# A graph network with mixture-of-experts layers: expert results scattered to token order, combining stages without identity matmuls

**Profile.** The page is one execution under the profiler, slowest core; times in us unless marked ns, Lnnn a source line. Parts: engine busy times, 40 slices in busy tenths (PEclk is TensorE's granted clock), DMA queues, the critical chain, the costliest instruction groups (busy, mean ns, idle before and its releaser), DMA issues. The chain is left out here.

```text
span 1740.3 us, 23009 instructions
## 1 busy us (share of the span) xinstructions
PE 1324.4 (76%) x6569; PEld 1017.3 (58%) x6570; DVE 815.2 (47%) x2315; ACT 398.6 (23%) x1007; POOL 765.0 (44%) x775
## 2 busy tenths in 40 slices
PE   1067888996992999683879897978670499999795
PEld 0056666665881787442768786867560266667442
DVE  7356666643565444244445454444374233333244
ACT  2123333334331333221111111111120022222121
POOL 1576676530354111672666665666067001001382
PEclk7579999998995999886899998989855699999755
DMA  6233232216224433343333332333294422111133
GB/s 150 97 104 86 80 92 84 76 46 174 69 66 116 131 108 97 90 117 89 91 87 88 89 88 82 89 83 94 72 320 123 116 66 66 60 61 57 53 101 91
DMA packets 122924, 167.49 MB, mean 96 GB/s; under 512 B 41334, under 2 KB 93511, under 8 KB 122812
## 3 DMA queue, kind: packets, MB, share of 16 engines
q0 software_dynamic: 52640, 101.02, 20.3%
q1 hardware_dynamic: 68343, 63.16, 12.3%
q10 hardware_dynamic: 1844, 2.12, 0.5%
HBM read 121.30 MB, written 45.34 MB: 96 GB/s over the span
## 5 line engine op out<-in xcount | busy, mean ns | idle before, releaser
L1062 POOL DMA_INDIRECT arena<-xn_dram,shared x270 | 262.9, 974 | 178.5 <-issue 70.2
L596 POOL DMA_INDIRECT arena<-xn_dram,shared x180 | 188.7, 1048 | 97.7 <-issue 46.9
L1975 POOL DMA_DIRECT2D slots_out<-shared x58 | 42.0, 723 | 386.2 <-DVE shared L1954 384.2
L1874 PE MATMUL bank<-arena,work 128*128 x464 | 174.1, 504 | 22.4 <-DVE work L1939 12.5
L1540 POOL DMA_INDIRECT slots_in<-tok,pos_in x100 | 122.6, 1226 | 152.5 <-DVE pos_in L1679 117.0
L1922 ACT ACTIVATE work<-bank,vecs 128x128 f32<-128x128 f32 x352 | 103.6, 366 | 336.3 <-PE bank L1881 336.2
L1888 PE MATMUL bank<-arena,work 128*128 x704 | 171.9, 381 | 0.5 <-DMA arena<-in_L_ffn_w_dram 0.5
L2025 POOL DMA_INDIRECT arena<-slots_out,pos x100 | 121.8, 1218 | 42.0 <-issue 39.9
L1153 PE MATMUL bank<-tok,arena 125*125 125x256 f32 x500 | 131.6, 405 | 4.3 <-issue 4.2
L1888 PEld LDWEIGHTS bank<-arena,work 128*128 128x128 f32 x704 | 124.7, 190 | 14.7 <-issue 2.6
L1132 PE MATMUL bank<-arena 128*125 128x256 f32 x540 | 130.7, 384 | 0.0
(11 more groups left out here) (305 smaller groups left out, 2391.4 us busy)
## 6 DMA issues: line engine op xcount, KB each, us to landing
arena<-in_L_ffn_w_dram SPq DMA_DIRECT2D x32, 512.0 KB
work<-slots_in SPq DMA_DIRECT2D x116, 128.0 KB
slots_out<-shared POOLq DMA_DIRECT2D x58, 256.0 KB
arena<-xn_dram,shared POOLq DMA_INDIRECT x450
arena<-in_L_ffn_w_dram SPq DMA_DIRECT2D x16, 256.0 KB
xn_dram<-xres SPq DMA_DIRECT2D x5, 625.0 KB
slots_in<-zero_rows SPq DMA_DIRECT2D x24, 128.0 KB
xres<-in_x_dram SPq DMA_DIRECT2D x5, 560.0 KB
```

The source lines that it names most:

```text
L596: nc.gpsimd.indirect_dma_start(out=rows16[:, slot, 0:2 * D], out_offset=None, in_=xn16_dram[:, :], in_offset=bass.IndirectOffsetOnAxis(ap= ...
L1062: nc.gpsimd.indirect_dma_start(out=ring[:, slot, :], out_offset=None, in_=xn_dram[:, :], in_offset=bass.IndirectOffsetOnAxis(ap=win_src[:, ...
L1874: last = nc.tensor.matmul(psum[w % S][:, 0:F], xT[:, w % S, c * 128:(c + 1) * 128], w1s[:, ds(experts[w] * (DC * F) + c * F, F)], start=(c ...
```

**Timings so far.**

| what | before |
|---|---|
| time, median of 3 runs (lowest, highest) | 1740.77 us (1739.93, 1745.04) |
| profiled execution: its time, its span | 1742.28 us, 1740.3 us |
| busy: PE, DVE, ACT, POOL | 76%, 47%, 23%, 44% |
| first expert stage, first combine | to 702 us, 702 to 800 us |
| second expert stage, second combine | to 1630 us, 1630 to 1740 us |
| period of a token tile in the second combine (L2044 at 1701.56 and 1704.91 us in the chain) | 3.35 us |
| DMA over the span, best of 40 slices | 96 GB/s, 320 GB/s |

**Task.**

```python
x = x + L0_gnn(layernorm(x))                    # x: 3125 tokens x 256
x = x + moe(layernorm(x), E=8,  F=256, gelu)    # top 2, out = tokens + sum of w*y
x = x + L1_gnn(layernorm(x))
x = x + moe_ln(layernorm(x), E=16, F=512, relu)

def moe_ln(x, ...):                             # the last stage ends in this
    topk_vals, topk_idx = jax.lax.top_k(x @ gate_w + gate_b, 2)
    topk_w = softmax(topk_vals)
    h = relu(x @ w1[e] + b1[e]);  y_e = h @ w2[e] + b2[e]
    y = x + sum_k topk_w[k] * y_e[topk_idx[k]]
    return layernorm(y) * gamma + beta
```

**Patch.**

- A token's row in `dispatch` carries two more numbers: its first row in the results (2 x token) and its second expert. The slots' places (`pos`) are no longer computed.
- `experts_stage`: VectorE works out the result row of each slot (first row + 1 if the tile's expert is the token's second; a spare row for padding), and GpSimd scatters each tile's results to `y_dram`, which is in token order. `tok` (layer 0) or beta (layer 1) is added to `xres` by GpSimd at the start of the stage.
- `combine`: SP loads `y_dram` in six parts. ScalarE scales the first rows, VectorE the second and adds the bias product from PSUM; GpSimd and VectorE add them to the total; ScalarE normalises by scale and shift; in layer 1 VectorE multiplies by gamma and GpSimd adds the residual. There are 8 batches where there were 6.

```diff
                         for k in range(2):
                             nc.gpsimd.indirect_dma_start(
                                 out=slots_in[:, :], out_offset=bass.IndirectOffsetOnAxis(ap=pos_in[:, t, k:k + 1], axis=0),
-                                in_=tok[:, t, :], in_offset=None).then_inc(s_sc, 16)
+                                in_=tok_t[:, t, :], in_offset=None).then_inc(s_sc, 16)
...
                     def xT_copy(i, w):
 
                         dve.wait_ge(s_xt, i * G + w + 2)
+                        dve.wait_ge(s_stored, i * (G // 2) + w // 2 + 1)
+                        pair = slice(w % S, w % S + 2)
+                        nc.vector.tensor_tensor(second[:, w // 2 % 2, :], xin[:, pair, D + 1], expert_of[:, ds(i * G + w, 2)], ALU.is_equal).then_inc(s_pay, 1)
+                        nc.vector.tensor_tensor(first_row[:, w // 2 % 2, :], xin[:, pair, D], spare_row[:, ds(i * G + w, 2)], ALU.min).then_inc(s_pay, 1)
+                        dve.wait_ge(s_pay, i * G + w + 2)
+                        last = nc.vector.tensor_tensor(y_row[:, w % G:w % G + 2], first_row[:, w // 2 % 2, :], second[:, w // 2 % 2, :], ALU.add)
+                        last.then_inc(s_ix, 1)
                         dve.wait_ge(s_h, i * G + w + 2)
                         nc.vector.tensor_copy(xT[:, w % S:w % S + 2, :],
                                               psum[4 + w % S // 2][:, :].rearrange("p (w d) -> p w d", w=2)).then_inc(s_xc, 1)
...
-                            dve.wait_ge(s_stored, i * (G // 2) + q + 1)
+                            dve.wait_ge(s_stored, 2 + i * (G // 2) + q + 1)
+                            dve.wait_ge(s_sum, 1)
                             nc.vector.tensor_copy(y_out[:, q % 2, :, :], psum[6 + q % 2][:, :].rearrange("p (w d) -> p w d", w=2)).then_inc(s_oc, 1)
 
...
+                    pool.iota(spare_row, [[128, MOST_TILES]], base=2 * N, channel_multiplier=1,
+                              allow_small_or_imprecise_dtypes=True).then_inc(s_spare, 1)
+                    pool.sem_inc(s_stored, 4)
+                    if layer == 0:
+                        pool.tensor_tensor(xres[:, :, :], xres[:, :, :], tok[:, :, :], ALU.add).then_inc(s_sum, 1)
+                    else:
+                        pool.wait_ge(s_gb, 32)
+                        pool.tensor_tensor(xres[:, :, :], xres[:, :, :], fbet_bc[0:P, :].unsqueeze(1).broadcast_to([P, T, D]), ALU.add).then_inc(s_sum, 1)
 
                     def body(i, experts, count, more):
                         for q in range(count // 2):
                             pool.wait_ge(s_oc, 2 + i * (G // 2) + q + 1)
                             pool.sem_inc(s_went, 1)
-                            pool.dma_start(slots_out[ds((i * (G // 2) + q) * 256, 256), :].rearrange("(w p) d -> p w d", w=2),
-                                           y_out[:, q % 2, :, :]).then_inc(s_yo[q % 2], 16)
+                            for w in range(2):
+                                nc.gpsimd.indirect_dma_start(
+                                    out=y_dram[:, :], out_offset=bass.IndirectOffsetOnAxis(ap=y_row[:, 2 * q + w:2 * q + w + 1], axis=0),
+                                    in_=y_out[:, q % 2, w, :], in_offset=None).then_inc(s_yo[q % 2], 16)
                             if q:
-                                pool.wait_ge(s_yo[(q - 1) % 2], (i * (G // 4) + (q - 1) // 2 + 1) * 16)
+                                pool.wait_ge(s_yo[(q - 1) % 2], (i * (G // 4) + (q - 1) // 2 + 1) * 32)
                                 pool.sem_inc(s_stored, 1)
...
-            NQ = 10
-            BATCH = [0, 5, 10, 15, 20, 23, T]
+            BATCH = [0, 3, 6, 9, 12, 15, 18, 21, 23, T]
             B = len(BATCH) - 1
+            LOAD = [0, 2, 6, 12, 18, 23, T]
             first = layer == 0
-            ygath = view(arena, 0, [NQ, D], P)
-            part = view(arena, NQ * D, [4, D], P)
...
+                    y_rows = y_dram[0:2 * N, :].rearrange("(t p k) d -> p t k d", p=P, k=2)
+                    for b in range(len(LOAD) - 1):
+                        for p0, p1 in ((0, 112), (112, P)):
+                            sp.dma_start(y_in[p0:p1, LOAD[b]:LOAD[b + 1], :, :], y_rows[p0:p1, LOAD[b]:LOAD[b + 1], :, :]).then_inc(s_y[b], 16)
...
-
-                    def first_rows(t):
-
-                        pe.wait_ge(s_part, t + 1)
-                        nc.tensor.matmul(psum[2 + t % 4][0:P, 0:D], ident[0:P, 0:P], part[:, t % 4, :], start=False, stop=True).then_inc(s_first, 1)
-
                     for t in range(T):
-                        if t >= 2:
-                            pe.wait_ge(s_cc, t - 1)
-                        nc.tensor.transpose(psum[t % 2][0:E, 0:P], comb[:, t, :], ident[0:P, 0:P]).then_inc(s_ct, 1)
+                        if t % 4 == 0:
+                            pe.wait_ge(s_cc, t // 4 + 1)
                         if t >= 4:
-                            pe.wait_ge(s_c, t - 3)
-
-                        to = psum[2 + t % 4][0:P, 0:D]
-                        nc.tensor.matmul(to, ident[0:P, 0:P], tok[:, t, :], start=True, stop=False)
-                        if first:
-                            nc.tensor.matmul(to, ident[0:P, 0:P], xres[:, t, :], start=False, stop=False)
-                        pe.wait_ge(s_cc, t + 1)
-                        nc.tensor.matmul(to, combT[0:E, t % 4, :], b2e, start=False, stop=False).then_inc(s_bb, 1)
-                        if t:
-                            first_rows(t - 1)
-                    first_rows(T - 1)
+                            pe.wait_ge(s_two, t - 3)
+                        nc.tensor.matmul(psum[2 + t % 4][0:P, 0:D], combT[0:E, t // 4 % 2, (t % 4) * P:(t % 4 + 1) * P], b2e,
...
+                    def normalise(t):
...
+                        nc.scalar.activation(tok[:, t, :], total[:, t, :], ACT.Identity, scale=rstd[:, t:t + 1],
+                                             bias=shift_v[:, t:t + 1]).then_inc(s_n if first else s_norm, 1)
...
+                def _(pool):
+                    def first_rows(t):
+                        pool.wait_ge(s_scaled, t + 1)
+                        pool.tensor_tensor(total[:, t, :], total[:, t, :], y_in[:, t, 0, :], ALU.add).then_inc(s_one, 1)
+
+                    def second_rows(t):
+                        if on_pool(t):
+                            pool.wait_ge(s_one, t + 1)
+                            pool.wait_ge(s_two, t + 1)
+                            pool.tensor_tensor(total[:, t, :], total[:, t, :], y_in[:, t, 1, :], ALU.add).then_inc(s_psum, 1)
+
+                    def residual(t):
+                        pool.wait_ge(s_gain, t + 1)
+                        pool.tensor_tensor(tok[:, t, :], tok[:, t, :], xres[:, t, :], ALU.add).then_inc(s_n, 1)
+
+                    BEHIND = 10
+                    first_rows(0)
+                    for t in range(T):
+                        if t + 1 < T:
+                            first_rows(t + 1)
+                        second_rows(t)
+                        if not first and t >= BEHIND:
+                            residual(t - BEHIND)
+                    if not first:
+                        for t in range(T - BEHIND, T):
+                            residual(t)
+                    def second_scaled(t):
+                        loaded(dve, t)
+                        dve.wait_ge(s_bb, t + 1)
+                        nc.vector.scalar_tensor_tensor(y_in[:, t, 1, :], y_in[:, t, 1, :], wts[:, t, 1:2], psum[2 + t % 4][0:P, 0:D],
+                                                       ALU.mult, ALU.add).then_inc(s_two, 1)
+
+                    def second_rows(t):
+                        if not on_pool(t):
+                            dve.wait_ge(s_one, t + 1)
+                            dve.wait_ge(s_two, t + 1)
+                            nc.vector.tensor_tensor(total[:, t, :], total[:, t, :], y_in[:, t, 1, :], ALU.add).then_inc(s_dsum, 1)
+
+                    def statistics(t):
+                        if on_pool(t):
+                            dve.wait_ge(s_psum, pool_sums(t))
+                        else:
+                            dve.wait_ge(s_dsum, dve_sums(t))
+                        nc.vector.bn_stats(st6[:, t, :], total[:, t, :]).then_inc(s_st, 1)
```

More of the change, by code:

```diff
@@ L2038, in _, with comb_transposes @@
                         last.then_inc(s_vt, 1)
+                    def comb_transposes(g):
+                        if g >= 2:
+                            pe.wait_ge(s_cc, g - 1)
+                        for t in range(4 * g, min(4 * g + 4, T)):
+                            last = nc.tensor.transpose(psum[g % 2][0:E, (t % 4) * P:(t % 4 + 1) * P], comb[:, t, :], ident[0:P, 0:P])
+                        last.then_inc(s_ct, 1)
+                    comb_transposes(0)
+                    comb_transposes(1)
@@ L2063, in _ @@
                 @block.scalar
                 def _(act):
[L2065 to L2074 removed]
+                    act.dma_start(b2e, b2).then_inc(s_b2, 16)
```

(71 more changed lines are left out.)

186 lines of the change are left out of this document (84 added, 102 removed).

**Forecast.** The prediction took TensorE and GpSimd together to bound each combining stage, with GpSimd the longest engine after the change. Its terms summed as 1741-88-10+14=1657 us, range 1632 to 1692.

**Effect.** Change in run time: -4.2%.

The changed kernel takes 1668.26 us (1655.97 to 1671.0, 9 runs) against 1740.48 us (10 runs): a ratio of 0.9575, with a 95% interval of 0.9551 to 0.9599. The forecast was 1657 us, 1632 to 1692.

A forecast was written before the change was run, and what follows sets the result against it.

The forecast's parts named there:

- TensorE and GpSimd together: Combining stages: both engines bound each; in the last TensorE is busy 75.6 of 83 us at half clock, GpSimd 61.6.
- 43 and 45 us less forecast: Two combines: 55 us in place of 98 and 65 in place of 110, 88 us less together.
- forecast stages of 55 and 65 us: First and last combine after the change: start, GpSimd's adds and tail, expected to take 55 and 65 us.
- 8 us to the first tile: Start of each combine: about 8 us until the first tile is in and scaled.
- 33 or 42 us of GpSimd adds: Combines, GpSimd as longest engine: 50 adds in the first, 63 in the last, at 661 ns each.
- 10 us of tail: End of each combine: about 10 us for statistics, normalising and the last store.
- 98 and 110 us: Combines before the change: first from about 702 to 800 us, last with its tail from 1630 to 1740.
- The 12 us for 58 pairs of expert tiles: Expert stages: 12 us charged over 58 pairs and two drains, for two scatters per pair and VectorE's index sums.
- The 10 us from beta: Second expert stage: beta add leaves VectorE, which waited 41.0 us for gamma and added for 6.8; frees about 10 us.
- The 2 us for wider rows in dispatch: Dispatch: rows made wider by the change were charged 2 us.
- The strongest way to a slower kernel: GpSimd and VectorE double expected combining times, each expert pair waits 2 us: about 1770 us; chance of slower 0.03.
- Forecast -84 us: Whole kernel: 88 us less from combines, 10 less from beta, 14 more for expert pairs and dispatch, from 1741 to 1657.

**Why the prediction was right in its sum, and which terms were off.**

**Main cause.** The saving comes from the two combining stages, 102.1 and 106.2 us before, 57.9 and 64.8 after, and most of it needs the whole rebuild, since three bounds lay close over each other there. For a token tile GpSimd issued two gathers in about 3.0 us, TensorE took 3.35 us of matmuls at half clock in the last stage, and under both lay TensorE's transpose of the combining weights, ScalarE's copy of it and the bias product that waits for the copy, one tile at a time. Of the 85.5 us that the two give, 77.1 lie between the statistics of the first and of the last token tile. The kernel before without the token and residual matmuls kept its time (0.9995); with plain loads in place of the gathers it took 0.992; with both, 0.9941, at 2.98 us for a tile; with the transposes also one tile ahead, 0.9825, at 2.50 us. From the other side, the changed kernel's 0.9575 became 0.9871 with identity matmuls put back and 1.0276 with the gathers put back (1723.94 and 1797.95 us); in the latter 32.7 us more pass ahead of the first tile's statistics in the two combines, as 16 gathers stand ahead of GpSimd's first add. The tail behind the last tile's statistics is a part of its own, 17.8 and 18.0 us before and 9.6 and 11.6 after: 14.5 us that none of the edits to the kernel before touched (17.8 to 18.1 us in all of them). Smaller batches and a normalising shared with ScalarE and GpSimd are the likely reason; no run puts them back.

**What bounds the combining stages: right as far as it went.** TensorE and GpSimd together was the reading. Leaving out the token and residual matmuls gave 0 and 2.8 us in the two combines, plain loads in place of the gathers 14.4 and 0.8. The reading lacked the round trip from TensorE over ScalarE and back. That did no harm to the sum, since the change transposes four tiles at once, so that the round trip no longer comes with every tile; where only the gathers and the token and residual matmuls were removed, the same reading gave 1680 to 1700 us, and the kernel took 1738.61.

**The combines after the change: 43 and 45 us less forecast, 44.2 and 41.3 measured.** Here several errors cancel. The forecast stages of 55 and 65 us are more than their own terms, which were 8 us to the first tile, 33 or 42 us of GpSimd adds and 10 us of tail: 51 and 60. They measured 57.9 and 64.8. The stages before were taken as 98 and 110 us, 702 to 800 and 1630 to 1740; by their first instructions they run from 705.2 to 807.3 and from 1634.1 to 1740.3, 102.1 and 106.2. The 4 us too few in one and too many in the other do no harm to the sum. For the first combine 33 us of GpSimd adds were forecast, and 33.8 measured; for the tails 10 us each, and 9.6 and 11.6 measured. The 8 us until the first tile is added were 14.4 in the first combine (713.34 to 727.71 us), for ScalarE's first work there is a copy of the weights that TensorE transposes, and TensorE waits for weights and bias of the next layer until 722.98 us. In the last combine the first add came after 5 us, but GpSimd then waited for loads up to 1612 us, 18 us into the stage, with the DMA at 244 GB/s. The 63 adds of GpSimd there were forecast at 42 us and took 49.4, 769 to 809 ns each in place of 661, where VectorE's instructions with two operands in SBUF run beside them; in the first combine, where VectorE has hardly any, they took 677 ns.

**The 12 us for 58 pairs of expert tiles: right in size, wrong in place.** They were charged for two scatters of a pair in place of one store, and for the sums of row numbers on VectorE. The pairs cost almost nothing: from first to last store the stages grew by 1.8 and 1.3 us. The scatters cost GpSimd 0.97 us each, not the 1.2 that was taken from the gathers. The cost is at the ends. With plain stores in place of the scatters the two borders between expert stage and combine were 2.6 us shorter each, and the stages 1.6 and 0.9. And the first expert stage reached its first scatter 5.7 us later, a term that the forecast didn't have: GpSimd's 12.64 us sum of the tokens held VectorE's first comparison for 7.83 us, and TensorE's first product came 13.3 us after the first load in place of 8.0. With the sum held back the comparison took 0.16 us and the product came after 8.1 us; the first scatter then came only 2.1 us earlier, because weights and another held comparison ended next, and the whole stage was no shorter (150.8 us in place of 150.6). In all the stages and borders lost 14.1 us where 12 were charged, 5.4 at the borders, 3.0 in the loops, 5.7 at the start.

**The 10 us from beta: the mechanism right, the size off.** Taking the beta sum off VectorE was to free about 10 us. Before, VectorE added until 1373.2 us and the first product began at 1374.2, 18.9 us after the stage's first load; after, it began after 8.0 us. But the second products then waited 3.0 us for weights, and the first scatter came only 5.9 us sooner; with beta put back on VectorE the stage lost 4.6 of them.

**The 2 us for wider rows in dispatch: not there.** From first to last scatter the two dispatch stages took 94.5 and 82.5 us before, 93.2 and 83.7 after.

**The strongest way to a slower kernel** was that GpSimd and VectorE lengthen each other until the combining stages take twice the forecast, and that each pair of expert tiles waits 2 us. GpSimd's adds grew by a factor of 1.2 and the stages kept to the forecast; the pairs did not wait. Its price of about 1770 us was added up wrongly: with nothing saved, 1741 and 116 less 20 are 1837.

**The sum.** Forecast -84 us; -81.5 between the profiles, -72 between the medians. The last 9 us are, as far as the profiles tell, in no changed stage: the second graph layer's gathers took 404.8 us in the profile of the changed kernel and 416.2 to 420.5 in profiles of five variants of it (410.2 in the kernel before, 412.4 to 415.0 in four variants of that). Why is open.

**What to carry to other kernels.**

When several engines are busy in a stage, taking work from one says little: ask what each tile costs on every engine alone, and on the round trips between them, and count only what is left of the largest. A serial step hidden under another shows only once that one is gone. Look at the tail of a stage by itself: here it gave 14.5 us that no count of work per tile shows. In these runs a long add moved to GpSimd was off the path only where VectorE had nothing to do with two SBUF operands meanwhile, and scatters in place of stores were paid mostly at the stage's end, where the barrier waits for them (5.3 of 7.8 us).

**What the runs showed of the hardware that was not expected.**

- **A long GpSimd add held VectorE's instruction with two SBUF operands until it ended.** A comparison of two elements took 7.83 us and another 2.48, each until GpSimd's long add ended, where it takes 0.16; copies out of PSUM ran beside the same add at their usual 0.42 us. In the last combine VectorE's multiplication by gamma, both operands in SBUF, took 389 ns at best and 654 on average beside GpSimd's adds; its multiplication by the token's weight, one row in SBUF and one in PSUM, took 467, as against 479 in the kernel before, where GpSimd had no adds. The Trainium skill, SBUF — State Buffer, section "Who interferes with whom", says that a VectorE instruction with two SBUF inputs contends with a GpSimd instruction that reads SBUF, and one with at most one such input, outside VectorE's two-port modes, doesn't. The traces agree, with these numbers.
- **Less work for TensorE came with a lower clock.** Without two identity matmuls for each tile its granted clock in the first combine was 0.50 in place of 0.82, and it was busy 64.29 us of 81 with 131 matmuls in place of 67.30 with 232. With plain loads in place of the gathers, and all matmuls kept, it was 0.84. With identity matmuls put back into the changed kernel it was 0.87 over the first combine in place of 0.53. Removing matmuls and gathers together, at 0.50, left the first combine at 100.8 us, when plain loads alone had it at 87.7; no run parts the clock's share in that from the round trip's, but at the same clock of 0.50, with the transposes one tile ahead, it took 89.4.
- **What an indirect DMA cost GpSimd went with its rows, not with its direction.** The 116 scatters of expert results, 128 rows of 1 KB each, took it 970 ns on average, and the 270 gathers of 128 such rows in the second graph layer 976. With 125 rows the combine's 100 gathers took 1218 ns before, and the 100 scatters of dispatch 1226. Why three rows fewer cost more, no run tells.
